# Tokens routed to experts: a dense sort into 16 tiles and 23 (tile, expert) pairs, in place of 23 padded tiles

### Which function is being tuned?

```python
gate_scores = jax.nn.softmax(jnp.einsum('btd,de->bte', x, Wg) + bg, axis=-1)
top1_idx = jnp.argmax(gate_scores, axis=-1)
top1_mask = jax.nn.one_hot(top1_idx, NUM_EXPERTS, dtype=x.dtype)
top1_weight = jnp.sum(gate_scores * top1_mask, axis=-1, keepdims=True)
h = jax.nn.silu(jnp.einsum('btd,edh->bteh', x, W1) + b1)
o = jnp.einsum('bteh,ehd->bted', h, W2) + b2
y = jnp.sum(o * top1_mask[..., None], axis=2) * top1_weight
...
x = x + _L0_xattn_ref(_layernorm(x, axis=-1), ctx_1024, ctx_1024, ...)
x = x + _L0_ffn_ref(_layernorm(x, axis=-1), ...)
```

### What was edited?

Tokens are sorted by expert with no gap between the experts, so that they fill 16 tiles, and an expert's range may begin and end within a tile. Each (tile, expert) overlap is a pair, 23 at most, and the expert loop runs over pairs, with the tile's and the expert's number both loaded into registers. There are 16 gathers, all issued before the first scatter, and 16 scatters; scatter t waits until pair t+7 is finished. Each gathered row carries its expert's rank besides its weight; for each pair a new VectorE instruction makes the weight zero for tokens of other experts, and the result is added to the residual in place. Transposed tiles stay in one large buffer, and a transpose and its copy happen 16 times instead of 23. The multiplication that makes `in_tile` moves from GpSimd to VectorE, `in_lane` is made in four pieces, and the table of pairs is computed by VectorE in a longer series of small instructions, most of them behind the one that writes the gather's indices.

```diff
+PAIRS = TILES + EXPERTS - 1
+ROW = 2 * D + 2
+WEIGHT, RANK = 2 * D, 2 * D + 1
...
-            ts = [P, TILES, SLOT_TILES]
-            pool.wait_ge(late_consts_in, 16)
-            pool.wait_ge(is_tile_done, 1)
-            pool.tensor_tensor(in_tile[:, :, :], is_tile[:, :, :], const("token_number").unsqueeze(2).broadcast_to(ts),
-                               ALU.mult).then_inc(in_tile_done, 1)
             last_row = pool.to_reg(TOKENS - 1)
             pool.wait_ge(indices_done, 1)
             pool.wait_ge(rows_out, 64)
             pool.wait_ge(weights_out, 16)
-            def gather(i):
-                u = i % RING
-                if i >= RING:
-                    pool.wait_ge(scattered[u], 16 * (i // RING))
-                pool.indirect_dma_start(out=got_rows[u][:, :], out_offset=None, in_=token_rows[:, :],
-                                        in_offset=bass.IndirectOffsetOnAxis(ap=indices[:, 0, i:i + 1], axis=0),
-                                        bounds_check=last_row, oob_is_err=False).then_inc(got[u], 16)
-            def scatter(i):
-                pool.wait_ge(out_done, i + 1)
-                if i == 0:
-                    pool.wait_ge(targets_done, 1)
+            for t in range(TILES):
+                pool.indirect_dma_start(out=got_rows[:, t, :], out_offset=None, in_=token_rows[:, :],
+                                        in_offset=bass.IndirectOffsetOnAxis(ap=indices[:, t:t + 1], axis=0),
+                                        bounds_check=last_row, oob_is_err=False).then_inc(got[t], 16)
+            for t in range(TILES):
+                pool.wait_ge(out_done, t + EXPERTS)
                 pool.indirect_dma_start(out=out[:, :],
-                                        out_offset=bass.IndirectOffsetOnAxis(ap=indices[:, 1, i:i + 1], axis=0),
-                                        in_=got_rows[i % RING][:, 0:D], in_offset=None,
-                                        bounds_check=last_row, oob_is_err=False).then_inc(scattered[i % RING], 16)
-            AHEAD = RING - 2
-            for i in range(AHEAD):
-                gather(i)
-            for i in range(SLOT_TILES):
-                if i + AHEAD < SLOT_TILES:
-                    gather(i + AHEAD)
-                scatter(i)
-            for u in range(RING):
-                pool.wait_ge(scattered[u], 16 * len(range(u, SLOT_TILES, RING)))
+                                        out_offset=bass.IndirectOffsetOnAxis(ap=indices[:, t:t + 1], axis=0),
+                                        in_=got_rows[:, t, D:2 * D], in_offset=None,
+                                        bounds_check=last_row, oob_is_err=False).then_inc(scattered, 16)
+            pool.wait_ge(scattered, 16 * TILES)
...
-            et = [P, EXPERTS, TILES]
             ranks = hidden_banks[0][:, 0:P].rearrange("p (t e) -> p t e", e=EXPERTS)
             counts = hidden_banks[1][:, 0:P]
             chain(nc.vector.tensor_tensor_scan(counts_to[:, :, :].rearrange("p e t -> p (e t)"),
...
+                                               const("ones"), counts, 0.0, ALU.mult, ALU.add))
             before = step(nc.vector.tensor_tensor(counts_before[:, :, :], counts_to[:, :, :],
                                                   counts.rearrange("p (e t) -> p e t", e=EXPERTS), ALU.subtract))
-            dve.wait_ge(dve_step, used)
-            tiles_of = step(nc.vector.tensor_reduce(n_tiles[:, :], tiles_used[:, :, :], AX.X, ALU.add))
+            ends = step(nc.vector.tensor_scalar(edges[:, 1, :], counts_to[:, :, TILES - 1], float(P - 1), None, ALU.add))
             dve.wait_ge(dve_step, before)
             placed = step(nc.vector.tensor_tensor(place[:, :, :], ranks,
                                                   counts_before[:, :, :].rearrange("p e t -> p t e"), ALU.add))
...
+            starts = step(nc.vector.tensor_copy(edges[:, 0, :], counts_before[:, :, 0]))
             dve.wait_ge(dve_step, placed)
             own_place = step(nc.vector.tensor_tensor(place_chosen[:, :, :], place[:, :, :], chosen[:, :, :], ALU.mult))
-            dve.wait_ge(dve_step, ends)
-            based = step(nc.vector.tensor_tensor(base[:, :], end_tile[:, :], n_tiles[:, :], ALU.subtract))
+            dve.wait_ge(dve_step, max(starts, ends))
+            shifted = step(nc.vector.tensor_scalar(edge_tiles[:, :, :], edges[:, :, :], 7, None, ALU.logical_shift_right))
             dve.wait_ge(dve_step, own_place)
...
+            slotted = step(nc.vector.tensor_reduce(slot_f[:, :], place_chosen[:, :, :], AX.X, ALU.add))
+            dve.wait_ge(dve_step, shifted)
+            spanned = step(nc.vector.tensor_tensor(spans[:, :], edge_tiles[:, 1, :], edge_tiles[:, 0, :], ALU.subtract))
+            dve.wait_ge(dve_step, slotted)
+            whole = step(nc.vector.tensor_copy(slot[:, :], slot_f[:, :]))
+            used = step(nc.vector.tensor_tensor(occupied[:, :], counts_to[:, :, TILES - 1], counts_before[:, :, 0], ALU.is_gt))
             dve.wait_ge(dve_step, whole)
...
+            step(nc.vector.tensor_scalar(slot_bits[:, 0, :], slot[:, :], 7, None, ALU.logical_shift_right))
+            halves = step(nc.vector.tensor_scalar(slot_bits[:, 1, :], slot[:, :], P - 1, None, ALU.bitwise_and))
+            dve.wait_ge(dve_step, max(spanned, used))
+            pairs = step(nc.vector.tensor_tensor(pairs_of[:, :], spans[:, :], occupied[:, :], ALU.mult))
+            dve.wait_ge(dve_step, halves)
+            nc.vector.tensor_copy(slot_parts[:, :, :], slot_bits[:, :, :]).then_inc(tiles_done, 1)
+            dve.wait_ge(tiles_done, 1)
+            dve.wait_ge(converted, 4)
+            tt = [P, TILES, TILES]
+            chain(nc.vector.tensor_tensor(is_tile[:, :, :], slot_parts[:, 0, :].unsqueeze(2).broadcast_to(tt),
+                                          iota_h[:, 0:TILES].unsqueeze(1).broadcast_to(tt), ALU.is_equal))
+            nc.vector.tensor_tensor(in_tile[:, :, :], is_tile[:, :, :], token_h[:, :].unsqueeze(2).broadcast_to(tt),
+                                    ALU.mult).then_inc(tiles_done, 1)
+            tl = [P, QT, P]
+            for c in range(4):
+                tiles = slice(QT * c, QT * c + QT)
+                nc.vector.tensor_tensor(in_lane[:, tiles, :], iota_h[:, :].unsqueeze(1).broadcast_to(tl),
+                                        slot_parts[:, 1, tiles].unsqueeze(2).broadcast_to(tl), ALU.is_equal
+                                        ).then_inc(lanes_done, 1)
+            dve.wait_ge(dve_step, pairs)
+            chain(nc.vector.tensor_tensor_scan(end_pair[:, :], const("ones")[:, 0:EXPERTS], pairs_of[:, :],
+                                               0.0, ALU.mult, ALU.add))
+            pe_ = [P, PAIRS, EXPERTS]
+            step(nc.vector.tensor_tensor(past_end[:, :, :],
+                                         const("iota")[:, 0:PAIRS].unsqueeze(2).broadcast_to(pe_),
+                                         end_pair[:, :].unsqueeze(1).broadcast_to(pe_), ALU.is_ge))
             dve.wait_ge(inverse_done, 1)
...
+            nc.vector.tensor_copy(indices[:, :], y_banks[0][:, 0:TILES]).then_inc(indices_done, 1)
+            chain(nc.vector.tensor_tensor(lead[:, :], edge_tiles[:, 0, :], end_pair[:, :], ALU.subtract))
+            experted = step(nc.vector.tensor_reduce(pair_expert_f[:, :], past_end[:, :, :], AX.X, ALU.add))
+            chain(nc.vector.tensor_tensor(lead[:, :], lead[:, :], pairs_of[:, :], ALU.add))
+            dve.wait_ge(dve_step, experted)
+            step(nc.vector.tensor_scalar(pair_expert[:, :], pair_expert_f[:, :], float(EXPERTS - 1), None, ALU.min))
+            last = EXPERTS - 1
+            nc.vector.memset(lead_step[:, last:EXPERTS], 0.0)
+            chain(nc.vector.tensor_tensor(lead_step[:, 0:last], lead[:, 1:EXPERTS], lead[:, 0:last], ALU.subtract))
+            step(nc.vector.tensor_scalar(pair_rank[:, :], pair_expert_f[:, :], -1.0, float(EXPERTS), ALU.mult, ALU.add))
+            chain(nc.vector.tensor_tensor(past_lead[:, :, :], past_end[:, :, :],
+                                          lead_step[:, :].unsqueeze(1).broadcast_to(pe_), ALU.mult))
+            chain(nc.vector.tensor_reduce(pair_lead[:, :], past_lead[:, :, :], AX.X, ALU.add))
+            chain(nc.vector.tensor_tensor(pair_tile_f[:, :], pair_lead[:, :], const("iota")[:, 0:PAIRS], ALU.add))
+            nc.vector.tensor_scalar(pair_tile[:, :], pair_tile_f[:, :], float(TILES - 1), None, ALU.min
+                                    ).then_inc(pairs_known, 1)
 
 
             dve.wait_ge(expert_w_in, 64)
-            dve.wait_ge(experts_known, 1)
+            dve.wait_ge(pairs_known, 1)
 
             def fetch_w1(i, r):
-                e = dve.value_load(tile_expert[0:1, bass.ds(i, 1)], min_val=0, max_val=EXPERTS - 1)
+                e = dve.value_load(pair_expert[0:1, bass.ds(i, 1)], min_val=0, max_val=EXPERTS - 1)
                 dve.wait_ge(hidden_done, START + i - 1)
```

(128 more changed lines are left out.)

75 lines of the change are left out of this document (17 added, 58 removed).

### What did one profiled run look like?

How to read it: one execution, slowest core, us unless ns; L and a number is a source line. 1 busy time by engine, 2 the same in 40 slices (tenths; PEclk the granted TensorE clock), 3 DMA queues, 4 the chain that set the end, 5 groups by cost and what they waited for, 6 DMA issues and landing times.

```text
span 163.1 us, 3809 instructions
## 1 busy us (share of the span) xinstructions
PE 127.9 (78%) x1208; PEld 92.8 (57%) x1208; DVE 98.7 (61%) x267; ACT 75.0 (46%) x200; POOL 78.6 (48%) x93
## 2 busy tenths in 40 slices
PE   7677789999999965799783385999999999778100
PEld 2155466566556531666441133899999999668100
DVE  0465268879789769669836972266566665544100
ACT  3116475486468372247858000556555555435000
POOL 1124286497443320030000177777777777777740
PEclk9978999999999999999998589599999999999755
DMA  4990010112898000000463203344222121321100
GB/s 118 324 320 13 22 32 9 33 32 68 340 434 350 14 4 0 0 0 4 151 230 134 4 0 84 99 99 96 67 65 81 53 83 47 93 59 48 48 4 0
DMA packets 11906, 14.93 MB, mean 92 GB/s; under 512 B 3840, under 2 KB 10116, under 8 KB 11632
## 3 DMA queue, kind: packets, MB, share of 16 engines
q1 hardware_dynamic: 9760, 10.32, 18.9%
q0 software_dynamic: 1840, 4.08, 9.8%
q10 hardware_dynamic: 288, 0.30, 0.8%
HBM read 11.54 MB, written 3.61 MB: 93 GB/s over the span
## 4 chain that ended last, share of the span: by engine, by line
PE 54%; DVE 13%; POOL 7%; DMA 7%; ACT 6%; issue 6%; DVEq 2%; POOLq 0%; ACTq 0%
PE product_banks L1043 10%; PE score_banks L1034 6%; PE bank_y L842 5%; PE product_banks L884 4%; PE bank_y L1034 4%; DMA got_rows<-token_rows,indices 4%; PE bank_x L848 4%; PE score_banks L870 3%; POOL out L358 3%; DMA x_all<-in_x 3%; DVE sim L587 3%; PE score_banks L943 2%; PE bank_x L835 2%; PE score_banks L937 2%; POOL in_tile L334 2%
## 5 line engine op out<-in xcount | busy, mean ns | idle before, releaser
L350 POOL DMA_INDIRECT got_rows<-token_rows,indices x23 | 23.6, 1028 | 7.9 <-issue 6.7
L358 POOL DMA_INDIRECT out<-got_rows,indices x23 | 23.2, 1007 | 7.0 <-issue 4.9
L1043 PE MATMUL product_banks<-w_all,hiddenT 128*128 x184 | 25.2, 280 | 0.5 <-DVE y_bias L793 0.5
L520 ACT ACTIVATE hiddenT<-bank_y,b_all 128x128 f32<-128x128 f32 x48 | 13.7, 368 | 23.4 <-PE bank_y L1034 23.4
L1043 PEld LDWEIGHTS product_banks<-w_all,hiddenT 128*128 128x128 f32 x184 | 22.8, 195 | 0.8 <-issue 0.7
L587 DVE TENSOR_TENSOR sim<-score_banks,cst 128x1024 f32<-128x1024 f32 x16 | 18.8, 1215 | 0.0
L402 ACT ACTIVATE q_heads<-q_sum,cst 128x256 f32<-128x256 f32 x32 | 14.4, 503 | 9.1 <-POOL q_sum L290 9.1
L520 ACT ACTIVATE hiddenT<-score_banks,b_all 128x128 f32<-128x128 f32 x44 | 12.6, 368 | 11.1 <-PE score_banks L1034 9.2
L290 POOL TENSOR_TENSOR q_sum<-q_parts 128x256 f32<-128x256 f32 x8 | 5.8, 728 | 21.2 <-DVE q_parts L571 21.2
L819 PE MATMUL bank_y<-warm 128*128 128x512 bf16 x33 | 11.4, 509 | 4.4 <-DVE slot_parts L749 3.2
L783 DVE COPY w_now<-w_all 128x512 f32 x23 | 10.1, 439 | 7.7 <-issue 4.0
(11 more groups left out here) (129 smaller groups left out, 226.6 us busy)
## 6 DMA issues: line engine op xcount, KB each, us to landing
w_all<-in_w SPq DMA_DIRECT2D x2, 2048.0 KB, 10.5
token_rows<-rows SPq DMA_DIRECT2D x4, 512.0 KB, 3.4
x_all<-in_x SPq DMA_DIRECT2D x4, 256.0 KB, 5.7
ctx_in<-in_ctx SPq DMA_DIRECT2D x8, 128.0 KB, 2.5
cst<-in_consts SPq DMA_DIRECT2D x1, 820.0 KB, 5.5
b_all<-in_b SPq DMA_DIRECT2D x1, 512.0 KB, 13.6
wat<-in_w_attn SPq DMA_DIRECT2D x1, 448.0 KB, 5.1
got_rows<-token_rows,indices POOLq DMA_INDIRECT x23, 3.5
```

Of the source, the lines that this page charges most:

```text
L350: pool.indirect_dma_start(out=got_rows[u][:, :], out_offset=None, in_=token_rows[:, :], in_offset=bass.IndirectOffsetOnAxis(ap=indices[:, ...
L358: pool.indirect_dma_start(out=out[:, :], out_offset=bass.IndirectOffsetOnAxis(ap=indices[:, 1, i:i + 1], axis=0), in_=got_rows[i % RING][: ...
L520: last = nc.scalar.activation(hiddenT[r][:, c, :], h_bank[:, P * c:P * c + P], ACT.Silu, bias=b1_all[:, bass.ds(e * HC + c, 1)])
L1043: last = mm(y_banks[r][:, 0:D], hiddenT[r][:, c, :], w2_all[:, bass.ds((e * HC + c) * D, D)], start=(c == 0), stop=(c == HC - 1))
```

### How fast was the old version?

| | |
|---|---|
| time, median of 3 executions | 167.16 us (165.69 to 169.77) |
| time of the profiled execution | 164.9 us |
| its span, first to last instruction | 163.1 us |
| mean granted TensorE clock | 0.928 of full speed |
| busy: PE, DVE, ACT, POOL | 127.9, 98.7, 75.0, 78.6 us |
| chain that ended last: PE, DVE, POOL, DMA | 54%, 13%, 7%, 7% of the span |
| gathers (L350) and scatters (L358) on POOL | 23 of 1028 ns, 23 of 1007 ns |

### What was expected?

VectorE, with nothing to spare, was taken to bound the expert loop: span 163.1 + 4.8 (loop) + 0.6 (routing) - 3.9 (tail) = 164.6 us, 1.5 more than before; added to the median, 168.7 us, range 162.5 to 173.0.

### What happened to the run time?

The kernel now needs 7.5% more time.

The changed kernel takes 179.37 us (177.21 to 180.36, 4 executions) where the kernel before takes 166.43 us (165.56 to 169.77, 4 executions). The ratio is 1.0753, with a 95% interval of 1.0598 to 1.0908: 7.5% slower. The profiled execution took 179.05 us, with a span of 177.2 us (before: 163.1).

The account below looks back on a forecast made before the run.

Parts of the forecast that it names:

- no clear difference: Whole kernel: time within 2% of the kernel before, chance 0.40; slower by over 2% had 0.38, faster 0.22.
- the sum: Whole span: 163.1 before, plus 4.8 in the expert loop (50.4 in all), plus 0.6, minus 3.9, giving 164.6 us.
- routing: Before the first gather and weight copies: in_tile moves to VectorE at about 0.4 us, pair table delays copies; 0.6 us added.
- tail: After the last y_bias: 16 scatters without backlog, the last starting about 0.9 us after its y_bias; 3.9 us saved.
- one more register load per pair: Expert loop on VectorE: an added load costs about 0.25 us per pair, sized by idle gaps of 0.29 and 0.34.
- The mechanism: Expert loop: VectorE, at 1.92 us per pair, has nothing to spare, so its new work lengthens each interval.
- The masking and the addresses made from registers: Expert loop on VectorE: masking the weight plus register-made addresses cost 0.25 us per pair together.
- The fall after the last tile copy: Expert loop, 7 intervals after the first 13: without slotT's 0.28 us the interval goes from 2.42 to 2.14 us.
- The strongest way to the other side: Expert loop: loads and masking hide, costing 0.15 us per pair, not 0.50; time 161.0 us; faster by over 2% had 0.22.

### Why was the prediction wrong?

The forecast was 168.7 us, 162.5 to 173.0, with no clear difference as the likeliest case; measured were 179.37 us, 7.5% slower. The span was 177.2 us where the sum had 164.6. The loop alone took 12.6 us more than in the sum; 2.9 us of lower clock ahead of the routing, and 2.0 us and 1.0 us less than forecast in routing and tail, nearly cancel.

**The main cause** is that VectorE's instruction stream sets the pace of the expert loop in the changed kernel, and that the change puts a second register load directly behind the one ahead of y_bias (the addition of the second bias, once per pair). VectorE's time per pair went from 1.92 to 2.90 us, and the 22 intervals from 45.6 to 63.0 us. In the kernel before, one register load added at that place, and nothing else, brought the interval to 2.55 us and the loop to 55.2 us. In the changed kernel, with VectorE's tile number from a constant the loop fell to 50.8 us; with the expert's number kept in its register, which spares one of the two loads and computes all of the result, it fell to 50.7 us and the kernel to 165.73 us, with no difference shown from the kernel before (ratio 0.9953, 0.9879 to 1.0028).

**The failed step: "one more register load per pair (by those gaps about 0.25 us)".** The mechanism was right, VectorE had no slack; TensorE had none either (busy 31.85 us of 31.95 in the first 16 intervals before). The load was mis-sized: 0.62 us in place of 0.25, which is 0.37 of the 0.48 us by which a pair took longer than in the sum (2.90 against 2.42). The size was read from idle gaps of 0.29 and 0.34 us ahead of instructions with one load in front. A gap shows only what is left of a load after the instruction running on the engine has hidden its first part. The chain of the kernel before already had more of it (L781 is the load ahead of w_now, the copy of the first weight; L791 the one ahead of y_bias, L793):

```profile
138.61 0.30 DVEq L781
138.92 0.15 DVE slotT L788
139.06 0.08 DVEq L781
...
139.35 0.33 DVE w_now L783
...
139.71 0.19 DVEq L791
...
140.11 0.30 DVE y_bias L793
```

The first load shows 0.30 and then some 0.1 us, with the tile's copy running in its middle, 0.59 us from 138.61 to 139.20 in all; of the second, which stands behind a copy of 0.43 us, only 0.19 is left. A load behind another load hides nothing: in the changed kernel it spans 145.26 to 145.88, 0.62 us, and the added load in the kernel before cost 0.63. The Trainium skill, DMA: Bandwidth & Descriptors, section "Latency and other measured facts", gives a floor of about 600 ns for a `tensor_load` and says that the compiler unrolls fourfold to spread it; it does not say what is loaded from where. An estimate by that figure would have made the term 0.60 us. The runs here agree for a load with nothing to hide behind (0.62 and 0.63 us) and show less, about 0.3 us (144.94 to 145.26 in the chain), for one behind a running copy.

**The masking and the addresses made from registers, sized at 0.25 us together, came to about 0.36.** The masking with its own addresses measured 0.26 (the interval fell from 2.90 to 2.64 us without it). The other 0.1 us goes with the register address of the last instruction of a pair: it starts 0.43 us behind y_bias (143.39 to 143.82) in the changed kernel and 0.33 (140.11 to 140.44) in the kernel before.

**The fall after the last tile copy.** I had the interval 0.28 us shorter for 7 intervals, when VectorE has no transposed tile to copy. It went from 2.90 to 2.87 us: the copy had hidden part of the register load behind it. Without it w_now starts 0.77 us behind the last instruction of the pair, with it 0.79, and the gap ahead of w_now grew from 0.25 to 0.41 us. In all the loop took 12.6 us more than the 50.4 of the sum: 7.0 in the first 13 intervals, 5.3 in the next 7, 0.3 in the last two. Three intervals of 3.28, 3.26 and 3.09 us make 0.9 of it; what lengthens them stays open.

**A second limit was not in the prediction.** The change also gives TensorE a register load and register addresses ahead of each first layer. Alone it costs nothing (with TensorE's tile from a constant and nothing else the interval stayed at 2.90 us). But with VectorE's tile number from a constant, with or without the masking, the interval stopped at 2.37 us, with TensorE's weight load about 0.4 us late in each pair. With the tile's loads of both engines and the masking left out it was 1.91 us, the loop 42.7 us, and the time 158.29 us against 166.85 before. This is a third limit, TensorE's own work, at which the kernel before stood too (1.92 us); most of the 2.9 us that the loop gains lie in its last nine intervals, where the kernel before had some of up to 3.38 us. About 5% is what the dense sort was worth here without the tile's loads and addresses, and with results that lack the mask and use other tiles.

**The tail was right in direction, and more**: 4.9 us saved where I had 3.9; the last scatter starts 1.05 us after the last y_bias begins, in place of 4.77, and the end behind it takes 5.3 us in place of 6.5, which I had not forecast and whose cause stays open.

**Routing: I added 0.6 us, and it got 1.4 shorter** from `top`, the first reduction of the routing, to the first y_bias. The product that makes `in_tile` takes 0.43 us on VectorE, as I had put it. Up to the first gather 1.06 us are gained: 0.6 in the series of small instructions up to `slot_parts` (from 5.28 to 4.70 us), where I had no gain, and 0.5 from there to `indices` (from 4.17 to 3.71 us). Before, TensorE's inversion waited for GpSimd's `in_tile` until 95.83 us; now it runs behind the four pieces of `in_lane` and ends 0.32 us after the last. `past_end` held up nothing before: it ended at 96.04, and TensorE's product at 96.46. The table of pairs does delay the weight copies: the first starts 2.94 us after the first gather in place of 1.02. That this stretch still got 0.31 us shorter goes with the clock: the first layer of the second tile took 1.92 us in the kernel before, at a granted clock of 0.50 from 102.9 to 104.7 us, and 1.15 at full clock in the changed one.

**The strongest way to the other side** was that the loads hide behind work in flight. A load behind a running copy does hide in part (about 0.3 of 0.6 us stay), and it does not at the place where this change puts its load, behind another load.

### What carries over to other kernels?

Price a register load by the chain of waits, with the sequencer's pieces in it, and not by the idle gap: behind a copy of 0.43 us it cost about 0.3 us here, directly behind another load 0.63. Put each load behind a long instruction, keep in a register what is loaded twice, and count the loads of every engine of the loop, since the next limit (2.37 us on TensorE) stood right under the first (2.90 us on VectorE). In the loop, fewer DMAs, transposes and copies paid nothing, since the engine that sets the pace got 0.98 us more per pair; outside it, the tail with its fewer scatters was 4.9 us shorter.

### What did the runs show of the hardware?

One VectorE instruction on 128x1 elements (pair_weight) showed 0.27 us busy, nearly as much as one on 128x128 (0.28), and cost the interval 0.26 us with its addresses.

In the kernel before, GpSimd's `in_tile` took 2.72 us for 368 elements per partition while VectorE did `in_lane`, and VectorE's next instruction on two SBUF inputs, `past_end`, took 0.95. In the changed kernel, with nothing on GpSimd, the same kind of product took 0.43 us for 256 elements, and the same `past_end` 0.35. The timeline of the kernel before:

```profile
92.88 2.29 DVE L758 TENSOR_TENSOR in_lane<-iota_h,slot_parts 128x2048 f16<-128x2048 f16 x1
...
95.09 0.95 DVE L762 TENSOR_TENSOR past_end<-cst,end_tile 128x184 f32<-128x184 f32 x1
```

and of the changed one:

```profile
95.23 0.43 DVE L726 TENSOR_TENSOR in_tile<-is_tile,token_h 128x256 f16<-128x256 f16 x1
...
98.19 0.35 DVE L739 TENSOR_TENSOR past_end<-cst,end_pair 128x184 f32<-128x184 f32 x1
```

`in_lane` ends at 95.17, GpSimd's product at 95.83 and `past_end` at 96.04, which fits engines that take turns: 95.83 - 95.17 = 0.66 us for the product and 0.21 for the comparison behind it. That is less than the 0.35 us that the comparison takes by itself, so a part of it may have run before. The Trainium skill, SBUF — State Buffer, section "SBUF: two separate sides", says that a VectorE instruction with two SBUF inputs and a GpSimd instruction that reads SBUF hold a shared pair of ports exclusively, for a whole instruction; the times agree with that, and no run here tested it by itself.

The granted clock of one stretch, 66 to 71 us, was full (2.4 GHz) in the profiled execution of the kernel before and half (1.2 GHz) in that of the changed one, for the same instructions and after the same 1.08 us of idle time of TensorE behind VectorE's reciprocal: four matmuls that spread head_rstd took 1.10 and 2.05 us. It goes with 2.93 us of difference up to `top`. Why the clock fell in one and not in the other no run here shows.
